# Second operands of VectorE moved from SBUF into PSUM: node numbers, edge codes, scan ones, block bases and mixing scales

**Profiler page.** One profiled execution on the slowest core, in us unless ns is written; L12 is line 12 of the kernel. 1 busy time (PEld: TensorE's weight loads), 2 busy tenths in 40 slices (PEclk: granted clock), 3 DMA queues, 4 the chain that ended last, 5 costly groups with the idle time before them and its releaser, 6 DMA issues. The chain is left out here.

```text
span 2733.8 us, 32702 instructions
## 1 busy us (share of the span) xinstructions
PE 1831.8 (67%) x7228; PEld 1279.8 (47%) x7228; DVE 1146.5 (42%) x2434; ACT 639.7 (23%) x1508; POOL 1529.2 (56%) x1555
## 2 busy tenths in 40 slices
PE   4766666666766565656766656653978996359992
PEld 2444444455344444443444444442547664346671
DVE  8676766643611111114311111127934447742223
ACT  2211111111411111112311111113422443414440
POOL 0387877776167777773477777771522353204441
PEclk9999898999989999898898898886969998559996
DMA  4323233333233333332433333330000151202125
GB/s 114 94 87 95 83 93 89 91 95 92 85 111 104 106 104 103 105 104 85 121 105 103 106 105 105 102 93 24 0 16 0 33 161 30 93 10 64 64 64 156
DMA packets 112712, 232.20 MB, mean 85 GB/s; under 512 B 32683, under 2 KB 64245, under 8 KB 112331
## 3 DMA queue, kind: packets, MB, share of 16 engines
q0 software_dynamic: 64544, 175.49, 22.2%
q1 hardware_dynamic: 47273, 51.94, 6.4%
q10 hardware_dynamic: 770, 3.20, 0.3%
HBM read 194.29 MB, written 36.24 MB: 84 GB/s over the span
## 5 line engine op out<-in xcount | busy, mean ns | idle before, releaser
L804 POOL DMA_INDIRECT ga_got<-table_y,slot_row x1176 | 1200.3, 1021 | 466.0 <-issue 242.9
L829 PE MATMUL bank<-ga_got,ga_hot 128*125 x2928 | 843.9, 439 | 569.9 <-SPq L794 539.4
L829 PEld LDWEIGHTS bank<-ga_got,ga_hot 128*125 128x125 f32 x2928 | 594.5, 213 | 804.1 <-issue 712.7
L902 DVE TENSOR_TENSOR ga_hot<-consts,slot_dst 128x500 f32<-128x500 f32 (+1 forms) x372 | 249.1, 672 | 1006.4 <-PE bank L829 974.0
L883 ACT ACTIVATE aggr<-bank 125x256 f32<-125x256 f32 x300 | 115.2, 384 | 1318.1 <-PE bank L829 1318.1
L2013 POOL DMA_INDIRECT table_ys<-ex_y,ex_dest x56 | 55.4, 990 | 117.7 <-DVE ex_y L2093 117.7
L2008 POOL DMA_INDIRECT ex_xs<-table_h,ex_token x56 | 54.4, 972 | 98.3 <-SPq L2002 81.6
L2035 PE MATMUL bank<-ex_w,ex_xT 128*128 x224 | 107.1, 601 | 3.2 <-ACT ex_xT L2065 3.2
L2052 PE MATMUL bank<-ex_w,ex_hT 128*128 x448 | 106.6, 381 | 1.7 <-ACT ex_hT L2075 1.0
L738 PE MATMUL bank<-me_w_rel,me_hT 128*125 128x512 f32 x200 | 96.1, 605 | 0.0
L643 POOL COPY HT<-me_hT 128x250 f32 (+1 forms) x50 | 24.2, 483 | 125.1 <-ACT me_hT L712 125.1
(11 more groups left out here) (366 smaller groups left out, 2697.4 us busy)
## 6 DMA issues: line engine op xcount, KB each, us to landing
ga_got<-table_y,slot_row POOLq DMA_INDIRECT x1176, 2.8
table_y<-me_y SPq DMA_DIRECT2D x50, 224.0 KB
ex_w<-in_L_ffn_W SPq DMA_DIRECT2D x16, 512.0 KB
table_y<-fr_y SPq DMA_DIRECT2D x25, 224.0 KB
ex_got<-table_ys SPq DMA_DIRECT2D x10, 560.0 KB
X<-in_x POOLq DMA_DIRECT2D x5, 625.0 KB, 9.0
table_x<-ata_xt SPq DMA_DIRECT2D x25, 113.8 KB
table_h<-ro_HN SPq DMA_DIRECT2D x5, 560.0 KB
```

The lines of the kernel that those rows point to most:

```text
L804: nc.gpsimd.indirect_dma_start(got[:, t % RING, :], None, table_y, bass.IndirectOffsetOnAxis(ap=slots.row[:, t:t + 1], axis=0)).then_inc(g ...
L829: nc.tensor.matmul(sum_banks[:, bass.ds(bank, 1), :].rearrange("p o d -> p (o d)"), hot[:, QUAD * (step % HOTS) + i, :], got[:, bass.ds(sl ...
L902: v.tensor_tensor(hot[:, s:s + n, :], c.iota_f[:, 0:P].unsqueeze(1).to_broadcast(wide), slots.dst[:, pairs[0]:pairs[0] + n].unsqueeze(2).t ...
```

**Starting point.**

- median of three runs: 2727.68 us
- profiled execution, its own time / span: 2735.84 us / 2733.8 us
- busy: PE, DVE, ACT, POOL: 1831.8, 1146.5, 639.7, 1529.2 us
- gathers, line 804 on POOL: 1176, busy 1200.3 us, mean 1021 ns
- idle of POOL ahead of the gathers: 466.0 us, of it "issue" 242.9 us
- `ga_hot`, line 902 on DVE: 372 operations, busy 249.1 us, mean 672 ns

**Reference program.**

```python
xn = _layernorm(x, axis=-1)
h = xn
for l in range(3):
    xs = h[src]                                              # 50000 rows
    m = jnp.where(is_r0, xs @ W[l, 0], xs @ W[l, 1])         # by edge type
    agg = jax.ops.segment_sum(m, dst, num_segments=3125)
    hn = _layer_norm(agg, ln_gamma[l], ln_beta[l]) + bias[l] + h @ loop_w[l]
    h = jax.nn.relu(hn) if l < 2 else hn
...
# mix: per head of 32 columns, on xn
k = (qkv - mean) / (std + EPS) * kln_weight + kln_bias       # v alike
kv = einsum('bhnd,bhne->bhde', k, v) / N
out = einsum('bhnd,bhde->bhne', q, kv) + xn
x = x + h + out
```

**Modification.** One PSUM bank (the last) is set aside. The node numbers 0 to 127, once as float32 and once as float16 pairs, and a column of ones are copied into it at the start. For each group, the block bases are made in it and the three lists of edge codes (high part, low part, destination) are copied into it; for each part of the mixer, the means and the scales. VectorE's operations then read one operand there and the other in SBUF. The codes are kept one higher and the sum is mended by -9 when the slots are taken. The matmuls that turned pair data in the bank, and the blend banks, move one bank down.

```diff
@@ -141,6 +141,11 @@
         self.fin = self.sb(keep, "fin", [P, 4, WIN])
         self.psum = keep.enter_context(nc.psum_tensor("bank", [128, 8, 512], F32))
         self.banks = [self.psum[:, i, :] for i in range(8)]
+        kept = self.banks[7]
+        self.kept_f, self.kept_iota = kept[:, 0:128], kept[:, 128:256].bitcast(F16).rearrange("p (n e) -> p n e", e=2)
+        self.kept_one, self.kept_base = kept[:, 256:257], kept[:, 260:260 + WIN]
+        self.kept_codes = kept[:, 288:288 + 3 * GC // 2].rearrange("p (k e) -> p k e", k=3)
+        self.kept_mean, self.kept_scale = kept[:, 440:480], kept[:, 288:328]
         self.sems = []
 
     def sb(self, scope, name, shape, dt=F32, side=None):
@@ -218,7 +223,7 @@
             return c.sb(scope, "so_" + name, shape, dt)
 
         self.win, self.dst, self.hi, self.lo = (sb(n, [P, EC], F16) for n in ("win", "dst", "hi", "lo"))
-        self.counts, self.cum, self.base = sb("counts", [P, WIN]), sb("cum", [P, WIN + 1]), sb("base", [P, WIN])
+        self.counts, self.cum = sb("counts", [P, WIN]), sb("cum", [P, WIN + 1])
         self.first, self.passed = sb("first", [P, WIN + 1]), sb("passed", [PAIRS, WIN - 1])
         self.cols, self.mid = sb("cols", [PAIRS, 6]), sb("mid", [PAIRS, 1])
         self.rank, self.tmp = sb("rank", [P, GC]), sb("tmp", [P, GC])
@@ -270,8 +275,19 @@
         order.then(v.tensor_tensor(a, a, b, ALU.add))
         order.then(v.tensor_scalar(b, a, 1.0 / 8, -3.5 / 8, ALU.mult, ALU.add))
         order.then(v.tensor_scalar(high, b, ROUND, ROUND, ALU.add, ALU.subtract))
-        order.then(v.tensor_copy(self.hi[:, :], high))
-        order.then(v.scalar_tensor_tensor(out=self.lo[:, :], in0=high, scalar=-8.0, in1=a, op0=ALU.mult, op1=ALU.add))
+        order.then(v.tensor_scalar(self.hi[:, :], high, 1.0, None, ALU.add))
+        order.then(v.scalar_tensor_tensor(out=b, in0=high, scalar=-8.0, in1=a, op0=ALU.mult, op1=ALU.add))
+        order.then(v.tensor_scalar(self.lo[:, :], b, 1.0, None, ALU.add))
+        self.coded = order.k
+
+    def keep_constants(self, dve):
+
+
+        c, v, order = self.c, self.c.nc.vector, Order(dve, self.codes_s)
+        order.k = self.coded
+        order.then(v.tensor_copy(c.kept_f, c.iota_f))
+        order.then(v.tensor_copy(c.banks[7][:, 128:256], c.consts[:, 512:640]))
+        order.then(v.memset(c.kept_one, 1.0))
 
     def vector(self, dve, g):
 
@@ -293,14 +309,14 @@
         dve.wait_ge(self.counted, WIN * (turn + 1))
         flat = "p w e -> p (w e)"
         order.then(v.tensor_tensor_scan(scan[:, :, :].rearrange(flat), masks[:, :, :].rearrange(flat),
-                                        c.ones[0:P, 0:1].to_broadcast([P, WIN * GC]), 0.0, ALU.add, ALU.mult))
+                                        c.kept_one[0:P, :].to_broadcast([P, WIN * GC]), 0.0, ALU.add, ALU.mult))
         yield
         yield
         yield
 
         dve.wait_ge(self.totals, turn + 1)
         totals, before = c.banks[SUMS + 1][0:P, 0:WIN], c.banks[SUMS + 1][0:P, 32:32 + WIN]
-        cum, base, first, cols, mid = self.cum, self.base, self.first, self.cols, self.mid
+        cum, base, first, cols, mid = self.cum, c.kept_base[0:P, :], self.first, self.cols, self.mid
         order.then(v.tensor_tensor_scan(cum[:, 1:WIN + 1], totals, c.zeros[:, :].to_broadcast([P, WIN]), 0.0, ALU.add, ALU.add))
         order.then(v.scalar_tensor_tensor(out=base[:, :], in0=before, scalar=-1.0, in1=cum[:, 0:WIN], op0=ALU.add, op1=ALU.add))
         order.then(v.tensor_tensor(base[:, 1:WIN], base[:, 1:WIN], scan[:, 0:WIN - 1, GC - 1], ALU.subtract))
@@ -339,21 +355,24 @@
             return codes[:, start:start + COLUMNS].rearrange("p (i e) -> p i e", e=2).unsqueeze(2).to_broadcast(shape)
 
         def numbers(n):
-            return c.iota[0:P, 0:n, :].unsqueeze(1).to_broadcast([P, half, n, 2])
+            return c.kept_iota[0:P, 0:n, :].unsqueeze(1).to_broadcast([P, half, n, 2])
+        for k, values in enumerate((self.hi, self.lo, self.dst)):
+            order.then(v.tensor_copy(c.kept_codes[0:P, k, :], values[:, at].bitcast(F32)))
+        hi, lo, dst = (c.kept_codes[0:P, k, :].bitcast(F16) for k in range(3))
         yield
         for q in range(BATCHES):
-            b, here, there = q % 2, q * COLUMNS, g * GC + q * COLUMNS
+            b, here = q % 2, q * COLUMNS
             order.then(v.tensor_tensor(self.hot_tile[:, :, :, :], numbers(TILES), twos(self.tile, here, TILES), ALU.is_equal))
             order.then(v.tensor_tensor(self.hot_pair[:, :, :, :], numbers(PAIRS), twos(self.pair, here, PAIRS), ALU.is_equal))
             wait_from(dve, self.used, turn * BATCHES + q - 1)
             v.tensor_tensor(self.hot_row[:, b, :, :, :], numbers(SLOT), twos(self.row, here, SLOT), ALU.is_equal)
-            v.tensor_tensor(self.hot_code[:, b, :, 0:TILES, :], self.hot_tile[:, :, :, :], twos(self.hi, there, TILES), ALU.mult)
-            v.tensor_tensor(self.hot_code[:, b, :, TILES:2 * TILES, :], self.hot_tile[:, :, :, :], twos(self.lo, there, TILES), ALU.mult)
-            order.then(v.tensor_tensor(self.hot_code[:, b, :, 2 * TILES:CODES, :], self.hot_pair[:, :, :, :], twos(self.dst, there, PAIRS), ALU.mult))
+            v.tensor_tensor(self.hot_code[:, b, :, 0:TILES, :], self.hot_tile[:, :, :, :], twos(hi, here, TILES), ALU.mult)
+            v.tensor_tensor(self.hot_code[:, b, :, TILES:2 * TILES, :], self.hot_tile[:, :, :, :], twos(lo, here, TILES), ALU.mult)
+            order.then(v.tensor_tensor(self.hot_code[:, b, :, 2 * TILES:CODES, :], self.hot_pair[:, :, :, :], twos(dst, here, PAIRS), ALU.mult))
             dve.sem_inc(self.hots, 1)
             if q == 4:
                 dve.wait_ge(self.turned, turn + 1)
-                turned = c.banks[SUMS + 3][0:1, 0:512].rearrange("o (k p) -> o k p", k=4)
+                turned = c.banks[SUMS + 1][0:1, 0:512].rearrange("o (k p) -> o k p", k=4)
                 v.tensor_copy(slots.pair[:, g * PAIRS:(g + 1) * PAIRS, :].rearrange("o p k -> o k p"), turned[:, 0:2, 0:PAIRS])
                 needed = slots.need[:, g * QUADS:(g + 1) * QUADS, :].rearrange("o q k -> o k q")
                 v.tensor_copy(needed[:, :, 0:QUADS - 1], turned[:, 2:4, QUAD - 1:PAIRS:QUAD])
@@ -366,7 +385,8 @@
         moved = c.banks[SUMS + 2]
         order.then(v.tensor_copy(self.lo_sum[:, :], moved[:, TILES:2 * TILES]))
         order.then(v.tensor_scalar(slots.dst[:, g * PAIRS:(g + 1) * PAIRS], moved[:, 2 * TILES:CODES], -1.0, None, ALU.add))
-        order.then(v.scalar_tensor_tensor(out=slots.row[:, g * TILES:(g + 1) * TILES], in0=moved[:, 0:TILES], scalar=8.0, in1=self.lo_sum[:, :], op0=ALU.mult, op1=ALU.add))
+        order.then(v.scalar_tensor_tensor(out=self.lo_sum[:, :], in0=moved[:, 0:TILES], scalar=8.0, in1=self.lo_sum[:, :], op0=ALU.mult, op1=ALU.add))
+        order.then(v.tensor_scalar(slots.row[:, g * TILES:(g + 1) * TILES], self.lo_sum[:, :], -9.0, 0.0, ALU.add, ALU.max))
         dve.sem_inc(self.placed, 1)
         self.k, self.done = order.k, g + 1
 
@@ -382,7 +402,7 @@
         yield
         pe.wait_ge(self.paired, turn + 1)
         for k in range(4):
-            last = mm(c.banks[SUMS + 3][0:1, 128 * k:128 * k + PAIRS], self.cols[:, k:k + 1], c.ident[0:PAIRS, 0:PAIRS], start=(k == 0), stop=True, skip_group_check=True)
+            last = mm(c.banks[SUMS + 1][0:1, 128 * k:128 * k + PAIRS], self.cols[:, k:k + 1], c.ident[0:PAIRS, 0:PAIRS], start=(k == 0), stop=True, skip_group_check=True)
         last.then_inc(self.turned, 1)
         yield
         for q in range(BATCHES):
@@ -442,6 +462,7 @@
                 sort.codes(dve, raw, work)
                 dve.wait_ge(zeroed, 2)
                 dve.wait_ge(consts, 16)
+                sort.keep_constants(dve)
                 steps = sort.vector(dve, 0)
                 for _ in range(5):
                     next(steps)
@@ -558,7 +579,8 @@
             order.then(v.tensor_reduce(mean, x, AX.X, ALU.add))
             order.then(v.tensor_scalar(mean, mean, 1.0 / HC, None, ALU.mult))
             yield
-            order.then(v.tensor_tensor(xc, x, mean.unsqueeze(2).to_broadcast(wide), ALU.subtract))
+            order.then(v.tensor_copy(c.kept_mean[0:P, :], mean))
+            order.then(v.tensor_tensor(xc, x, c.kept_mean[0:P, :].unsqueeze(2).to_broadcast(wide), ALU.subtract))
             order.then(v.tensor_tensor(sq, xc, xc, ALU.mult))
             yield
             order.then(v.tensor_reduce(dev, sq, AX.X, ALU.add))
@@ -591,7 +613,9 @@
             wait_from(dve, self.z_used, PART * (g - 1))
             x = c.X[:, g * PART:(g + 1) * PART, :].rearrange("p t (k h e) -> p (t k) h e", k=2, e=HC)
             z = self.z[:, g % 2, :, 0:128].rearrange("p a (h e) -> p a h e", e=HC)
-            mean, scale = (b[:, g * PART * HEADS:(g + 1) * PART * HEADS].rearrange("p (a h) -> p a h", h=4).unsqueeze(3).to_broadcast(wide) for b in (self.mean, dev))
+            for kept, values in ((c.kept_mean, self.mean), (c.kept_scale, dev)):
```

(8 more changed lines are left out.)

**Predicted.** GpSimd's back-to-back gathers in the first layer were taken to bound the kernel. 70 us to win, less about 10 for operands that stay, 8 for VectorE's own need and 2 for copies, left 50 us: 2677 us, range 2658 to 2710 us.

**Effect.** The edit saved 2.7% of the run time.

The changed kernel takes 2654.28 us, the median of four runs from 2652.84 to 2655.04 us, against 2728.31 us for the kernel before in the same measurement: a ratio of 0.973, 95% interval 0.9718 to 0.9742, or 74.0 us less. The forecast was 2677 us with a range from 2658 to 2710 us: the direction was right, and the time lies 3.7 us under the range.

The account below looks back on a forecast made before the run.

Parts of the forecast that it names:

- That GpSimd's gathers set the pace, and that two SBUF operands hold them up: First layer: gathers issue 0.30 us apart; one starting inside a two-SBUF-operand float16 operation takes 1.56 us, growing by 0.61 us.
- That VectorE's operations keep their duration with a PSUM operand: VectorE's changed operations: a float32 addition took 413 ns with a PSUM operand, 419 ns with two SBUF operands.
- The rival: VectorE's float16 operations reading PSUM lose their double rate, 1.4 us each, kernel about 2760 us; slower by over 0.2%: 0.11.
- 35 us a sort: Time that float16 operations at the float32 rate would add to each sort, the front's on the path.
- That layers 1 and 2 keep their time: Second and third layers: gathers already show 0.95 us, so no gain was expected there.
- The most to win in the first layer: First layer's gathers: at most 392 x 0.18 = 70 us to gain.
- What stays: Line 309 and the mixer's square keep two SBUF operands and should still cost about 10 us.
- The 8 us for VectorE's own limit in the sort batches: Batches: VectorE needs about 5 us a step against 4.0 us of gathers; the ring hides most, 8 us allowed.
- The 2 us for the copies and extra operations ahead of the first gather: Before the first gather: the change's copies and extra operations were to cost 2 us.

**Why the direction was right and the size was not.**

The main cause is shown. GpSimd issues 1176 gathers, in each of the three layers one after the other with a constant 0.30 us between them, and a gather that starts while VectorE runs an operation with two SBUF operands is lengthened by nearly the rest of that operation. With one operand in PSUM it isn't: the gathers' busy time falls from 1200.3 to 1122.9 us, 77.4 us, and the kernel from 2728.31 to 2654.28 us, 74.0 us. The cause was put back in parts: the six float16 operations of the sort batches alone with SBUF operands cost 35.2 us, the comparison that makes the 0/1 matrices 19.0 us, the scan with its column of ones in SBUF 15.9 us. The block bases and the mixer's operands, about 14 us of the gathers' time, were not put back alone.

The Trainium skill says it in "SBUF — State Buffer", in the section "Who interferes with whom": an instruction of VectorE with two SBUF inputs contends with a GpSimd instruction that reads SBUF, as its second input comes through a shared read interface. The runs agree: a gather that started 0.52 us into a 5.36 us scan took 5.58 us with the ones in SBUF and 0.95 us with the ones in PSUM.

Point by point:

- **That GpSimd's gathers set the pace, and that two SBUF operands hold them up, was right.** Doing the comparison twice in layers 1 and 2 (the second and the third) lengthened the gathers by 26.2 us in the layer where it had both operands in SBUF, and by nothing in the one where it had one in PSUM, for the same 83 us of additional VectorE time.
- **That VectorE's operations keep their duration with a PSUM operand was right.** The widest float16 operation took 826 ns before and 824 ns after. The rival, by which a float16 operation that reads PSUM loses its double rate and takes 1.4 us, for a kernel of about 2760 us, therefore did not come. (Its 35 us a sort were too many by its own rate: the six operations took 44 us a sort, which grows by about 31 us at 1.4 for 0.826 us.) The Trainium skill, "VectorE: DVE Perf Modes", section "Why PSUM operands drop a tier", caps an operation with a PSUM operand at its mode of two 16-bit elements a cycle, and at one element for float32. The trace agrees: 824 ns for 1280 elements are 0.64 ns an element, against 2758 ns for 2500, or 1.10 ns, in a float32 addition with a PSUM operand.
- **That layers 1 and 2 keep their time was wrong, and this is the step that failed most.** It was read from one stretch of 100 us, with 75.91/80 = 0.95 us a gather, and the lower end of the range was the first layer's 70 us alone. Whole layers show 377.10/392 = 0.962 us before and 370.56/392 = 0.945 us after: 16 of layer 1's gathers were over 1.0 us before, and none after. The two layers gave 6.5 + 6.6 = 13.1 us. With the comparison alone back in SBUF their gathers lost 9.7 us of it again.
- **The most to win in the first layer was sized too low**, at 70 us, because it was taken as the difference of two short stretches. The whole first layer had 446.02 us of gathers; at 0.946 us for each of 392 that is 75 us of waiting.
- **What stays was sized right in its total, by luck: its parts were not.** About 10 us was allowed for the two kinds of operation that keep two SBUF operands: the sort's wide multiplication at its full 2.76 us three times, 8.3 us, and the rest for the mixer's squares. The timeline of after puts 5.9 us on the multiplications and 4.6 us on the squares, 10.5 us of the 10.9 us that the first layer's gathers still wait.
- **The 8 us for VectorE's own limit in the sort batches was wrong: it cost the gathers nothing.** A batch takes VectorE 5.00 us in the changed kernel (its operation of 1280 elements comes at 329.33 and at 334.33 us), more than the 3.2 gathers of the same step at 1.25 us each, 4.0 us. But GpSimd went on issuing at 0.30 us gaps right through, and its idle time ahead of the gathers was 466.0 us before and 466.9 us after. That the ring of 49 tiles between GpSimd and TensorE took up the difference is likely but not shown: no run changed its length.
- **The 2 us for the copies and extra operations ahead of the first gather were 0.9 us** (from 108.46 to 109.34 us).

The sum of the forecast was 70 - 10 - 8 - 2 = 50 us. With the terms as measured it is 75 - 11 + 13 - 0 - 1 = 76 us, against 74.0 us. In the profiled executions the spans differ by more, 2733.8 - 2652.1 = 81.7 us; that profile of before ran 7.5 us over its median, and 3.7 us of the difference lie behind the last gather, where the change does nothing.

**What to carry to other kernels.**

Where GpSimd's indirect transfers set the pace, look at the timeline for gathers that are longer than their fellows and see which VectorE operation runs as they start; a lengthening that ends with the operation, to within 0.2 us, is this wait, and it can be removed without making VectorE any faster, by keeping one operand in a spare PSUM bank. A long operation is dear by its length, not only by its share of time: three scans of 5.36 us cost 13 us, and a column of ones that is read over and over counts as an operand too. Size such a gain from the whole of each stage, total busy time less count times the undisturbed duration, and not from a stretch that happens to look clean.

**What the runs showed of the hardware that was not expected.**

The wait is nearly one-sided and short at its source. A comparison of VectorE (the one that makes the 0/1 matrices) that started level with a gather took 0.71 us in place of 0.68, and one that started 0.08 us after a gather (903.48 against 903.40 us, before the change) took 0.68 us and left the gather at 0.95 us. Before the change 301 gathers had an operation with two SBUF operands start within 0.8 us behind their own start: 298 of them were not lengthened, and three were, with the operation 0.13 us behind. So it is at its start that a gather can be held up, and an operation that begins behind it seldom does it harm. In layers 1 and 2 the comparison waits for TensorE's sums and so tends to fall behind a gather's start: in layer 1, 73 of 122 began within 0.2 us after one, where gathers came every 1.25 us. That may be why 83 us of two-operand work cost only 6.5 us there. It was not tried with other timings, but a second comparison right behind the first brought layer 1 from 370.56 to 396.74 us, about four times that cost for twice the work.
